# TensorE transposes for x and the router rows, and a six-deep ring for gathered x, in an eight-core MoE block

### Which function is being tuned?

```python
xn = layernorm(x)                                   # x: 8 x 4096 x 1024 f32
# router, six experts, two per token
h = layernorm(xn @ r1_w + r1_b) * ln_g + ln_b       # 1024 -> 512
h = gelu(h)
p = softmax((h @ r2_w + r2_b) / temp + route_bias)  # 512 -> 6
top_v, top_i = top_k(p, 2)
probs = zeros.at[top_i].set(top_v)
hh = einsum('nd,edf->enf', xn, W1) + b1             # 1024 -> 1536
act = where(expert is even, gelu(hh), silu(hh))
moe = einsum('ne,end->nd', probs, einsum('enf,efd->end', act, W2) + b2)
# dense FFN
ffn = relu(xn @ fW1 + fb1) @ fW2 + fb2              # 1024 -> 4096 -> 1024
y = x + moe + ffn
```

### What does the change do?

The x of all chunks is transposed on TensorE within `up` (`turn_x`, at the groups in `TURN`), and so are the router's rows within `down` (`turn_hg`); ScalarE copies both out of PSUM (`x_evict`, `hg_evict`). The normalised rows alternate between `xn` and `hgG`. The x of chunk 1 is loaded between the first FFN weights, the router weights move ahead of the last ones, and chunk 0's router step moves into its `up`. In the expert stage the transposed x has a ring of six buffers, and the gather is issued five blocks ahead; it is still turned by DMA.

```diff
-E_XT = (36864, 38912)
+E_XT = (36864, 38912, 81920, 83968, 86016, 88064)
+NXT = 6
...
 RSQRT_SEED = 1597463007.0
 CASTS = 96
+TURN = {1: (13, 15, 24, 27)}
+TURN.update({c: (10, 12, 20, 24) for c in range(2, 7)})
...
+        def xraw(g):
+            if g < 4 or g >= 8:
+                b = yb if g in (2, 3) else xin
+                return b[:, (g % 2) * D:(g % 2 + 1) * D]
+            return big[:, O_X1 + (g - 4) * 2048:O_X1 + (g - 3) * 2048].bitcast(F32)
+
         def xn0(g):
-            o = O_H + (24 + 2 * g) * 512 if g < 4 else O_X1 + (g - 4) * 1024
-            return big[:, o:o + D]
+            if g < 4:
+                return big[:, O_H + (24 + 2 * g) * 512:O_H + (26 + 2 * g) * 512]
+            if g < 8:
+                return yb[:, (g - 4) * 512:(g - 3) * 512].bitcast(BF16)
+            return (hgG if g % 2 else xn)[:, :]
+
+        def hgv(i):
+            return (hgG if i < 2 else xn)[:, (i % 2) * HR:(i % 2 + 1) * HR]
+
...
+        def rh_bank(r, i):
+            return (PB[7], PB[3], PB[4], PB[5])[i] if r == 0 else RH[i % 2]
...
             def turn_x(g):
                 t.wait_ge(v_xn, g + 1)
-                ps = PB[3 + g % 4][:, :].bitcast(BF16)
+                if 4 <= g < 8:
+                    t.wait_ge(a_pe, g - 3)
+                elif g >= 8 and g % 4 == 0:
+                    t.wait_ge(v_y, 8 * (g // 4 - 1))
+                ps = turned(PB[3 + g % 4])
                 for k in range(KD):
                     mm = t.transpose(ps[:, k * 128:(k + 1) * 128], xn0(g)[:, k * 128:(k + 1) * 128], idB[:, 0:128])
                 mm.then_inc(s_px, 1)
 
-            def xt_ready(c):
-                if c < 2:
-                    t.wait_ge(a_pe, 4 * (c + 1))
-                else:
-                    t.wait_ge(d_xt, 64 * (c - 1))
+            def turn_hg(r, p):
+                t.wait_ge(a_g, 4 * r + 2 * p + 2)
+                t.wait_ge(v_he, 4 * r + 4)
+                t.wait_ge(a_h, NF * max(r, 1))
+                for i in (2 * p, 2 * p + 1):
+                    for k in range(4):
+                        o = (i % 2) * HR + k * 128
+                        mm = t.transpose(turned(RH[p])[:, o:o + 128], hgv(i)[:, k * 128:(k + 1) * 128], idB[:, 0:128])
+                mm.then_inc(s_hx, 1)
+
+            def xt_ready(c, i):
+                t.wait_ge(a_pe, 4 * c + i + 1)
 
...
             def router_h(r, i):
                 xo = xt0(r)
-                if i == 0 and r:
-                    t.wait_ge(v_rk, r)
-                    xt_ready(r)
-                if i == 1:
-                    t.wait_ge(a_h, NF * max(r, 1))
-                    if r == 1:
-                        t.wait_ge(v_he, 4)
-                if i >= 2:
-                    t.wait_ge(v_he, 4 * r + i - 1)
-                if r == 0 and i == 0:
-                    t.wait_ge(d_r, 32)
+                if r == 0:
+                    if i == 0:
+                        t.wait_ge(d_r, 32)
+                    else:
+                        t.wait_ge(a_pe, 4 + i)
+                else:
+                    xt_ready(r, i)
+                    if i == 0:
+                        t.wait_ge(v_rk, r)
+                    if i == 1:
+                        t.wait_ge(a_h, NF * r)
+                    if i >= 2:
+                        t.wait_ge(v_he, 4 * r + i - 1)
...
             def logits(r):
-                t.wait_ge(v_he, 4 * r + 3)
-                t.wait_ge(d_ht[0], 32 * (r + 1))
-                t.wait_ge(d_ht[1], 32 * (r + 1))
+                t.wait_ge(a_ht, 2 * r + 2)
...
+                    if c == 0 and f in (14, 16, 18, 20):
+                        turn_x(4 + (f - 14) // 2)
+                    if c == 0 and f == 24:
+                        for i in range(4):
+                            router_h(0, i)
                     if c and f == 0:
-                        xt_ready(c)
+                        for i in range(3, 4):
+                            xt_ready(c, i)
                         t.wait_ge(v_he, 4 * min(c + 1, NCH))
                         if c == 1:
                             t.wait_ge(v_y, 6)
                     if n >= 3:
                         t.wait_ge(a_h, n - 2)
-                    if c == 1 and f == 4:
-                        logits(1)
-                    if c == 1 and f == 14:
+                    if c == 1 and f == 12:
                         ranks(1)
+                    if c in TURN and f in TURN[c]:
+                        turn_x(4 * (c + 1) + TURN[c].index(f))
                     if c == NCH - 1 and f == 26:
                         table()
...
 
             def down_first():
-                router_h(0, 0)
-                router_h(0, 1)
                 for f in range(NF):
                     if f == 3:
-                        router_h(0, 2)
-                        router_h(0, 3)
+                        turn_hg(0, 0)
+                    if f == 5:
+                        turn_hg(0, 1)
+                    if f == 8:
+                        logits(0)
                     if f == 17:
-                        logits(0)
-                    if f == 24:
                         ranks(0)
-                    if f == 27:
+                    if f == 20:
                         router_h(1, 0)
                         router_h(1, 1)
+                    if f == 23:
+                        router_h(1, 2)
+                        router_h(1, 3)
...
                             if f == NF - 1:
                                 mm.then_inc(s_dn, 1)
-                router_h(1, 2)
-                router_h(1, 3)
                 for hn in (6, 7):
+                    if hn == 7:
+                        turn_hg(1, 0)
+                        turn_hg(1, 1)
                     t.wait_ge(v_y, dn_free(hn))
                     for f in range(NF):
                         mm = down_mm(hn, 3, hn - 6, f)
                     mm.then_inc(s_dn, 1)
+                logits(1)
 
             def down(c):
                 r = c + 1
...
                         if j == 0:
                             for i in range(4):
                                 router_h(r, i)
+                        if j == 2:
+                            turn_hg(r, 0)
+                        if j == 3:
+                            turn_hg(r, 1)
                         if j == 4:
...
-                x0 = E_XT[b % 2]
+                x0 = E_XT[b % NXT]
                 t.wait_ge(g_w1[b % 2], 16 * (b // 2 + 1))
-                t.wait_ge(g_xt[b % 2], 32 * (b // 2 + 1))
+                t.wait_ge(g_xt[b % NXT], 32 * (b // NXT + 1))
...
             def r_gelu(r):
                 for i in range(4):
                     a.wait_ge(v_af, 4 * r + i + 1)
-                    if 2 * r + i // 2:
-                        a.wait_ge(d_ht[i % 2], 16 * (2 * r + i // 2))
-                    a.activation(hgG[:, (i % 2) * HR:(i % 2 + 1) * HR], hc(i), AF.Gelu).then_inc(a_g, 1)
+                    if i == 0:
+                        if r:
+                            a.wait_ge(s_hx, 2 * r)
+                        if r >= 2:
+                            a.wait_ge(d_xs[0], 32 * (r - 1))
+                            a.wait_ge(d_xs[1], 32 * (r - 1))
+                    a.activation(hgv(i), hc(i), AF.Gelu).then_inc(a_g, 1)
+
+            def hg_evict(r):
+                for p in range(2):
+                    a.wait_ge(s_hx, 2 * r + p + 1)
+                    o = hgt0(r) + p * 1024
+                    a.activation(big[:, o:o + 1024], turned(RH[p]), AF.Copy).then_inc(a_ht, 1)
 
...
-                    if c == 1 and f == 8:
+                    if c == 1 and f == 4:
                         r_exp(1)
+                    if c in TURN and f + 1 in TURN[c]:
+                        x_evict(4 * (c + 1) + TURN[c].index(f + 1))
                     if c == 0:
+                        if f in (13, 15, 17, 19):
+                            x_evict(4 + (f - 13) // 2)
                         if f == 8:
                             a.dma_start(rep[:, :], dRep[:, :]).then_inc(d_rp, 16)
...
                     r_gelu(0)
+                    hg_evict(0)
                     r_exp(0)
                     r_gelu(1)
+                    hg_evict(1)
                 elif c + 1 < NCH:
                     r_gelu(c + 1)
+                    hg_evict(c + 1)
...
-                if g < 8:
-                    dst = xn0(g)
-                else:
-                    if g > 8:
-                        v.wait_ge(d_xs, 16 * (g - 8))
-                        v.wait_ge(d_xt, 16 * (g - 8))
-                    dst = xn[:, :]
-                v.tensor_scalar(dst, src, mv[:, 2 * i:2 * i + 1], rs[:, i:i + 1],
+                if g >= 8:
+                    if i < 2:
+                        v.wait_ge(s_hx, 2 * (g // 4))
+                    else:
+                        v.wait_ge(s_px, g - 1)
+                        v.wait_ge(d_xs[g % 2], 16 * ((g - 8) // 2))
+                v.tensor_scalar(xn0(g), xraw(g), mv[:, 2 * i:2 * i + 1], rs[:, i:i + 1],
```

(185 more changed lines are left out.)

### What did one profiled run look like?

The page is one execution under the profiler, slowest core; times in us unless marked ns, Lnnn a source line. Parts: engine busy times, 40 slices in busy tenths (PEclk is TensorE's granted clock), DMA queues, the critical chain, the costliest instruction groups (busy, mean ns, idle before and its releaser), DMA issues.

```text
span 1978.6 us, 27514 instructions; the slowest of 8 cores (1927.4 to 1978.6 us)
## 1 busy us (share of the span) xinstructions
PE 1757.6 (89%) x9914; PEld 967.0 (49%) x9914; DVE 595.2 (30%) x1389; ACT 709.7 (36%) x1255; POOL 438.8 (22%) x446
## 2 busy tenths in 40 slices
PE   6758829979989899899899999999899999699966
PEld 3323314434434344344344566667566766466633
DVE  2324414224343143232430123233223322123221
ACT  3200411211311312213113075666566665365642
POOL 2001020200201102002021033434234432343322
PEclk9979969989999999999999999999999999899988
DMA  9992585766846947668552676678998679996894
GB/s 199 195 162 42 123 88 108 104 98 133 122 87 143 134 98 111 101 141 124 88 110 89 224 191 118 140 183 185 144 193 157 120 138 192 238 147 122 168 124 71
DMA packets 191717, 269.90 MB, mean 136 GB/s; under 512 B 138928, under 2 KB 139312, under 8 KB 187856
## 3 DMA queue, kind: packets, MB, share of 16 engines
q0 software_dynamic: 51536, 178.23, 47.4%
q1 hardware_dynamic: 139472, 88.89, 25.4%
q10 hardware_dynamic: 576, 1.02, 0.2%
HBM read 418.47 MB, written 102.24 MB: 263 GB/s over the span
## 4 chain that ended last, share of the span: by engine, by line
PE 48%; DMA 32%; DVE 10%; issue 5%; SPq 2%; DVEq 1%; ACT 1%; POOL 0%; another core or an unknown queue 0%; POOLq 0%; ACTq 0%
PE ps L432 16%; PE ps L449 14%; PE ps L355 12%; DMA big<-xn 7%; DMA xin<-x 6%; DMA big<-r1buf 6%; PE ps L349 4%; DMA big<-hgG 4%; DMA y<-big,reps 3%; DMA yb<-x 3%; DVE bst L573 2%; DMA y<-yb 2%; PE ps L278 2%; DMA y<-xin,reps 1%; DVE xn L632 1%
## 5 line engine op out<-in xcount | busy, mean ns | idle before, releaser
L349 PE MATMUL ps<-big 128*128 128x512 bf16 x2024 | 443.7, 382 | 19.2 <-DVE yb L644 8.6
L355 PE MATMUL ps<-big 128*128 128x512 bf16 x2048 | 449.3, 381 | 0.0
L432 PE MATMUL ps<-big 128*128 128x256 bf16 x3552 | 402.6, 276 | 46.8 <-DMA big<-r1buf 43.2
L432 PEld LDWEIGHTS ps<-big 128*128 128x128 bf16 x3552 | 351.4, 99 | 100.8 <-issue 49.8
L449 PE MATMUL ps<-big 128*128 128x512 bf16 x1776 | 389.5, 379 | 2.6 <-issue 2.6
L532 ACT ACTIVATE big<-ps,bb,big 128x256 bf16<-128x256 f32 x576 | 280.9, 575 | 213.0 <-PE ps L432 212.7
L510 ACT ACTIVATE big<-ps,csts 128x512 bf16<-128x512 f32 x256 | 175.7, 687 | 424.8 <-PE ps L349 422.1
L349 PEld LDWEIGHTS ps<-big 128*128 128x128 bf16 x2024 | 198.4, 98 | 261.4 <-issue 27.3
L355 PEld LDWEIGHTS ps<-big 128*128 128x128 bf16 x2048 | 200.4, 98 | 241.2 <-issue 5.2
L449 PEld LDWEIGHTS ps<-big 128*128 128x128 bf16 x1776 | 173.6, 98 | 204.9 <-issue 3.5
L1102 POOL DMA_DIRECT2D ws<-eW x96 | 50.4, 526 | 701.6 <-PE ps L355 391.9
(11 more groups left out here) (117 smaller groups left out, 712.4 us busy)
## 6 DMA issues: line engine op xcount, KB each, us to landing
ws<-eW POOLq DMA_DIRECT2D x96, 384.0 KB
yb<-x SPq DMA_DIRECT2D x36, 512.0 KB, 6.4
y<-yb SPq DMA_DIRECT2D x32, 512.0 KB, 5.1
xin<-x SPq DMA_DIRECT2D x28, 512.0 KB, 7.2
big<-fW POOLq DMA_DIRECT2D x14, 1024.0 KB, 52.9
xs<-xn SPq DMA_DIRECT2D x24, 256.0 KB, 4.7
xs<-big SPq DMA_DIRECT2D x9, 256.0 KB, 17.6
big<-fW POOLq DMA_DIRECT2D x4, 512.0 KB, 44.1
```

The source lines that it names most:

```text
L349: mm = t.matmul(UPB[n % 3][:, :], big[:, O_W1 + f * 1024 + k * 128:O_W1 + f * 1024 + (k + 1) * 128], big[:, xo + k * 512:xo + (k + 1) * 51 ...
L355: return t.matmul(dn_bank(hn)[:, :], big[:, O_H + f * 512 + i * 128:O_H + f * 512 + (i + 1) * 128], big[:, O_W2 + f * 1024 + h * 512:O_W2 ...
L432: mm = t.matmul(EB[q][:, j * 256:(j + 1) * 256], big[:, w + f * 1024 + k * 128:w + f * 1024 + (k + 1) * 128], big[:, x0 + k * 256:x0 + (k ...
```

### What were the times without the change?

| | before |
|---|---|
| time, median of 3 runs | 2015.03 us (1999.75 to 2197.52) |
| the profiled execution's own time | 1980.18 us |
| its span, slowest core | 1978.6 us (the cores: 1927.4 to 1978.6) |
| TensorE busy | 1757.6 us, 89% |
| ScalarE, VectorE, GpSimd busy | 709.7, 595.2, 438.8 us |
| share of the chain that ended last | PE 48%, DMA 32%, DVE 10% |
| granted TensorE clock, that core's mean | 0.953 |

### Did it help?

The edit saved 6.2% of the run time.

The kernel became faster: 1886.99 us in the median (1855.32 to 2111.49, 4 runs) against 2007.39 us (1982.27 to 2197.52, 4 runs) for the kernel before in the same comparison, a ratio of 0.9385 (95% interval 0.9209 to 0.956). On another occasion it was 0.9368 (0.9302 to 0.9433). In some executions of each of these kernels the cores of one die show a lower granted clock and the time is some per cent longer (2111.49 and 2197.52 us are such); the ratios, and the single times told of the experiments, leave these out.

What follows compares the result with a forecast made beforehand. TensorE, busy 89% of 1978.6 us, was taken as the bound. Terms 139 - 24 - 10 + 20 = 125 us less gave 1855 us from the profiled run, 1890 us from the timed median; forecast between, 1878 us, range 1835 to 1928.

Steps and rivals of the forecast that it cites:

- the ring: Expert stage: with gathers five blocks ahead, about 5 of 43.2 us waiting for x not yet turned stays, 38 saved.
- the clock: Granted clock 0.60 in the stretch with the long gap, 1.00 in the next; shorter gaps give perhaps 20 us.
- The wait for the turned x: Before the router's first matmul in six middle chunks: 81.7 us falls to about 15 us, 67 us saved.
- The wait for the router's rows: Before the logits: 33.8 us goes to zero, as TensorE turns the router rows itself; 34 us saved.
- Router weights moved ahead of the last FFN weights, and the second weight load: First chunk: up matmuls lose up to 10 us, early end of down matmuls is limited; 10 us taken back.
- The transposes cost 24 us: Added TensorE work: 192 transposes of x and 128 of router rows cost 21 to 37 us, say 24.

Runs made afterwards that it cites:

- the repeated run: The changed kernel itself, run again unaltered as yardstick for the experiments that undo one part each: 1877.91 us, 0.9368 of the kernel before (0.9302 to 0.9433).

### Why was the prediction right, with the ring and the clock mis-sized?

**The main cause.** The kernel gained because x and the router's rows no longer pass through DMA transposes. With both put back and all else of the change kept, the ratio to the kernel before was 0.990 (0.984 to 0.996) instead of 0.937 (0.930 to 0.943); the two ratios come from two chips. With x alone put back it was 0.975 (0.965 to 0.985), with the rows alone 0.958 (0.950 to 0.966), on the chip that gave 0.937. With x put back, the last transpose of chunk 2's x, 256 KB (128 x 1024 x 2 bytes), landed 22.2 us after its issue began, and TensorE stood for 28.5 us. The issue alone held the SyncE queue for 17.5 us of these. Counted from the issue that is 12 GB/s, while the DMA engines were busy 0.95 of the stretch, 0.775 with GpSimd's queue, in which casts of expert weights stood. The Trainium skill, "DMA: Bandwidth & Descriptors", in "Latency and other measured facts", gives a DMA transpose with a non-contiguous middle dimension 261 GB/s; here other transfers shared the engines and the issue is counted in, and the measured 12 GB/s decides.

**The size.** Forecast were 1878 us, 1835 to 1928; measured 1886.99 us. The forecast sum was 125 us; the timed medians are 120 us apart (2007.39 to 1886.99), the profiled spans of the slowest cores 101 us (1978.6 to 1877.9). Those 101 us are 53 us in the `up`s of chunks 1 to 6, 26 us in the expert stage, 22 us in chunk 0 and 8 us in the `down`s of chunks 1 to 6, less 6 us that the last `up` lost and 2 us ahead of the first. So on the scale of the profiles the sum was 24 us too large, chiefly by the ring and the clock. That the forecast still came within 9 us of the median is partly luck: the profiled execution of the kernel before, from which the terms were read, was shorter (1980.18 us) than any of its timed ones. The terms, on those slowest cores:

- *The wait for the turned x falls from 82 to 15 us, as x comes through TensorE.* The saving held, its ends did not. An undisturbed `up` took 62.2 us before (55.3 us and 6.9 us of router matmuls) and 64.0 us after, with the transposes. The six `up`s of chunks 1 to 6 took 477.4 us and then 424.5 us, which leaves 104 us before and 40 us after for waits and for matmuls slowed behind them: 64 us saved, 67 forecast. What stayed is nearly three times the 15 us forecast, and part of it shows as waits of `up` for ScalarE's activations (20 us over the span) rather than for x. Over half of it was won in the `up` of chunk 1 (110.3 to 72.8 us).
- *The wait for the router's rows goes to zero.* Right. The `down`s of chunks 1 to 6 fell from 347.9 to 339.7 us, and the 22.7 us gap of the first chunk is gone.
- *Router weights moved ahead of the last FFN weights, and the second weight load, cost the first chunk 10 us.* The size was right, the loads only in part: TensorE's waits for FFN weights rose from 5.5 to 14.6 us, of which 8.0 us stand before the first weights queued behind the x of chunk 1 and 6.6 us before the first behind the router weights. `up` and `down` of chunk 0 together went from 170.8 to 149.3 us.
- *The ring saves 38 of 43 us.* This term was too large: the expert stage fell from 846.2 to 820.4 us, 26 us. The waits for the turned x went to zero, but 11.9 us of short pauses and 2.9 us for expert weights stand in their place. With the ring alone cut back to two, the typical core's expert stage lost 8 us and one core waited 53.3 us for turned x; the ratio went from 0.937 (0.930 to 0.943) to 0.955 (0.942 to 0.967), which overlap.
- *The transposes cost 24 us.* Too dear: eight followed each other at full clock in 0.45 us, so 40 groups of eight take 18 us, an estimate. The Trainium skill, "TensorE: Matmul & The Clock Gate", in "Part 4: PE-mode transpose", gives about 275 ns for a bf16 transpose in a kernel; single records in this trace last 216 to 314 ns, half of them 219 ns or less, but in a stream each took 56 ns, and the stream sets the cost.
- *The clock gives back 20 us.* This step failed. The granted clock of the slowest core rose from 0.953 to 0.979, yet the same matmuls (`up`, `down`, experts, router) were busy for 1755.7 us before and 1758.8 us after. The router's fell from 70.6 to 56.8 us, `up`'s rose from 443.7 to 458.4 us. Two things stand in its place. The low clock stood mostly in the gaps: of the span before, 188 us were at the lower of the two levels, half of full speed, and TensorE's instructions ran in 66 us of them; after, it was 78 us and 49 us. Half of 66 less 49 is about 8 us given back, an estimate. And the pauses moved: before, the router's matmuls followed the longest ones, now `up`'s do. In chunk 2's `up` 64 matmuls behind a pause took 15.66 us at a granted clock of 0.88 (331 to 345 us), and 64 without one 13.98 us at 1.00 (timeline of TensorE, changed kernel):

```profile
331.24 0.61 PE L281 MATMUL ps<-idB,hgG 128*128 128x128 bf16 x8 [3.59 <-ACT big L565]
331.68 15.66 PE L388 MATMUL ps<-big 128*128 128x512 bf16 x64
...
357.43 13.98 PE L388 MATMUL ps<-big 128*128 128x512 bf16 x64
```

### What carries over to other kernels?

A DMA transpose that TensorE waits for is to be priced by the traffic beside it, not by its bytes: in chunk 1 of the kernel before, three transposes of the same 256 KB held up the chain of work for 3.11, 21.89 and 18.26 us (the chain, line 999 issues them):

```profile
236.96 3.11 DMA big<-xn
255.20 21.89 DMA big<-xn
278.45 18.26 DMA big<-xn
```

Where the DMA is that busy, turn the block on TensorE inside a long run of matmuls, at 0.45 us for 128 x 1024 in bf16, and give ScalarE the copy. Price such a change from the stage in which the wait stands, here the first chunk beside the FFN weight loads and the second beside the casts of expert weights, and do not book a gain for the clock where the low clock falls into the gaps. A deeper ring may pay for the slowest of eight cores even where the median shows little: with two buffers one core waited 53.3 us, with six none. What it is worth to the kernel, 10 to 50 us in three runs, is not settled.

### What did the runs show of the hardware that was not expected?

Issuing a DMA transpose can itself hold the SyncE queue. With the router's rows put back, one issue beside the FFN weight loads took 18.33 us; with x put back, two in a row in chunk 1 took 6.42 and 17.45 us, where plain stores beside them took 0.33 and 0.91 us. Everything behind it in that queue waits.

ScalarE pauses while its input is ready and no engine of its core holds it back. The changed kernel's timeline of ScalarE and of TensorE:

```profile
208.30 0.69 ACT L565 ACTIVATE big<-ps,csts 128x512 bf16<-128x512 f32 x1 [1.13 <-PE ps L388]
218.60 1.84 ACT L565 ACTIVATE big<-ps,csts 128x512 bf16<-128x512 f32 x3 [9.61 <-remote]
```

```profile
204.71 8.58 PE L388 MATMUL ps<-big 128*128 128x512 bf16 x39
219.43 3.14 PE L388 MATMUL ps<-big 128*128 128x512 bf16 x7 [6.14 <-ACT big L565]
```

ScalarE stood for 9.61 us. Three groups of `up` lay finished in PSUM meanwhile, the first for about 8.6 us, and TensorE, which has three banks for them, waited 6.14 us. On the two worst cores of the repeated run eight or nine such pauses ahead of the expert stage came to about 40 us, on the other six to 17 us at most. The profile names no releaser, and the kernel before has them too (46.7 us on one core). In the profiled execution of the kernel before they stand only on cores 4 to 7, in that of the changed kernel almost only on cores 0 to 3. No run here tells their cause.
